# First slot of four chained cross-attention layers: scores ahead of the values, second half of the first keys moved to the second slot

**Trace summary.** How to read it: one execution, slowest core, us unless ns; L and a number is a source line. 1 busy time by engine, 2 the same in 40 slices (tenths; PEclk the granted TensorE clock), 3 DMA queues, 4 the chain that set the end, 5 groups by cost and what they waited for, 6 DMA issues and landing times.

```text
span 1017.7 us, 20133 instructions
## 1 busy us (share of the span) xinstructions
PE 965.1 (95%) x8028; PEld 824.6 (81%) x8028; DVE 728.2 (72%) x1261; ACT 575.1 (57%) x1193; POOL 412.0 (40%) x462
## 2 busy tenths in 40 slices
PE   7999999998889799999999999999999999988997
PEld 5667566555666699998899999999999999878997
DVE  4658899898678668854777666886667766776542
ACT  3456888787676544454554544455445554456442
POOL 3444589898886334310221223232222122264110
PEclk9999999999999999999999999999999999999999
DMA  9302000000000240024322334322221221200000
GB/s 304 97 1 84 1 2 1 1 1 1 2 1 1 58 172 1 1 84 146 104 76 72 103 116 132 120 91 84 84 78 55 77 84 42 84 2 11 22 21 32
DMA packets 31266, 62.30 MB, mean 61 GB/s; under 512 B 4419, under 2 KB 9285, under 8 KB 30533
## 3 DMA queue, kind: packets, MB, share of 16 engines
q1 hardware_dynamic: 31172, 61.02, 18.2%
HBM read 58.91 MB, written 2.10 MB: 60 GB/s over the span
## 4 chain that ended last, share of the span: by engine, by line
PE 73%; POOL 11%; DVE 7%; issue 4%; ACT 4%; DMA 0%; SPq 0%; POOLq 0%; DVEq 0%
PE work L916 11%; PE work L773 6%; PE work L775 6%; PE work L774 6%; PE work L1029 6%; PE scores L773 5%; PE scores L775 5%; PE scores L774 5%; PE work L993 5%; POOL pair L2152 3%; PE work L1011 2%; PE work L700 2%; PE work L635 2%; POOL pair L2155 2%; PE work L533 2%
## 5 line engine op out<-in xcount | busy, mean ns | idle before, releaser
L2108 POOL TENSOR_SCALAR stat<-stat 128x2 f32<-128x2 f32 (+2 forms) x50 | 11.6, 233 | 284.3 <-DVE stat L1163 282.8
L1575 DVE TENSOR_REDUCE smax<-scores 128x16 f32<-128x1024 f32 x32 | 39.2, 1225 | 111.4 <-PE scores L775 111.4
L916 PE MATMUL work<-ctxT,w 128*128 128x128 f32 x960 | 112.6, 275 | 0.2 <-DVE all_values L1560 0.2
L916 PEld LDWEIGHTS work<-ctxT,w 128*128 128x128 f32 x960 | 109.9, 192 | 0.8 <-issue 0.8
L2267 POOL TENSOR_TENSOR probs<-probs,smax 128x1024 f32<-128x1024 f32 x22 | 41.9, 1903 | 120.8 <-DVE smax L1600 120.8
L1977 ACT ACTIVATE all_keys<-work 128x512 fp32r<-128x512 f32 x64 | 38.2, 598 | 76.2 <-PE work L993 76.2
L773 PE MATMUL work<-all_values,pT_l_high 128*128 128x256 f32 x256 | 75.0, 293 | 3.5 <-DVE pT_l_low L1568 3.5
L773 PE MATMUL scores<-all_keys,src_l_high 128*128 128x256 f32 x256 | 74.1, 290 | 0.0
L775 PE MATMUL work<-all_values,pT_l_low 128*128 128x256 f32 x256 | 71.7, 280 | 0.0
L775 PE MATMUL scores<-all_keys,src_l_low 128*128 128x256 f32 x256 | 71.7, 280 | 0.0
L774 PE MATMUL work<-all_values,pT_l_high 128*128 128x256 f32 x256 | 71.7, 280 | 0.0
(11 more groups left out here) (212 smaller groups left out, 3084.9 us busy)
## 6 DMA issues: line engine op xcount, KB each, us to landing
w<-in_l_wk SPq DMA_DIRECT2D x32, 512.0 KB, 4.1
w<-in_l_wv SPq DMA_DIRECT2D x32, 512.0 KB, 5.0
w<-in_l_wq SPq DMA_DIRECT2D x8, 512.0 KB, 5.7
w<-in_l_wo SPq DMA_DIRECT2D x8, 512.0 KB, 6.0
x<-in_x SPq DMA_DIRECT2D x1, 2048.0 KB, 14.6
pair<-in_l_wo SPq DMA_DIRECT2D x4, 512.0 KB, 3.6
out<-x SPq DMA_DIRECT2D x8, 256.0 KB, 2.1
pair<-in_xT SPq DMA_DIRECT2D x1, 1536.0 KB, 8.9
```

The lines of the kernel that those rows point to most:

```text
L916: last = mm(bank[:, h * P:(h + 1) * P], w[:, c, h * K3:(h + 1) * K3], ctxT[:, c, p * P:(p + 1) * P], start=(c == 0), stop=(c == DC - 1))
L1575: v.tensor_reduce(m, s3, X, ALU.max).then_inc(d_lmax, 1)
```

**Timings so far.**

- median of 3 runs: 1018.9 us (1018.63 to 1023.31)
- profiled execution: 1019.49 us, span 1017.7 us
- PE busy: 965.1 us, 95%
- PEld busy: 824.6 us, 81%
- DVE busy: 728.2 us, 72%
- ACT busy: 575.1 us, 57%
- POOL busy: 412.0 us, 40%
- first of 40 slices (25.4 us each), in tenths: PE 7, DVE 4, ACT 3, POOL 3, DMA 9
- chain that ended last: PE 73%, POOL 11%, DVE 7%, issue 4%, ACT 4%

**Reference program.**

```python
def layer0(x, ctx, mask, Wq, Wk, Wv, Wo, gamma, beta, gate):   # 16 heads of 16
    a = layernorm(ctx) * gamma + beta        # the context is normalised, not x
    q, k, v = x @ Wq.T, a @ Wk.T, a @ Wv.T   # split into 16 heads
    s = (q @ k^T) / 4, masked by mask        # 256 x 64 per head and batch
    return x + tanh(gate) * (softmax(s) @ v) @ Wo.T
```

**Patch.** In slot 0 the order on TensorE is now: queries of unit 0, masks, first turn of the scores, transposes of the other 384 context tokens, second turn, values of unit 0 (bank 3), values of unit 1 (bank 2). The keys of the other 384 tokens are made in slot 1, in banks 2 and 3, one half on each side of the second turn of unit 1's scores. ScalarE and GpSimd follow: the key copies and the key diagonal of unit 2 move to slot 1, and the values of unit 1 are read from bank 2. The first transposes of probabilities wait for the copies of the context (d_aT) and no longer for the keys; the values of unit 2 wait until ScalarE has emptied bank 3 of the keys.

```diff
--- before.py
+++ after.py
@@ -558,7 +558,10 @@
                 L = LAYERS[layer]
                 e.wait_ge(s_in[f"l{layer}_wk"], 16)
                 if layer == 0:
+
                     e.wait_ge(d_aT, 2)
+                    e.wait_ge(a_vd, 2)
+                    e.wait_ge(a_qT, 2)
                 else:
                     e.wait_ge(s_in["ctxT"], 16)
                 src, w = aT if layer == 0 else ctxT, w_small[f"{L['name']}_wk"]
@@ -585,9 +588,15 @@
                 e.wait_ge(d_aT0 if u < 2 else d_aT, 2)
 
 
-                e.wait_ge(a_qT, max(u, 1))
-                e.wait_ge(a_vd, u)
-                e.wait_ge(a_rT, u - 2)
+                bank = work[2] if u == 1 else work[3]
+                if u == 1:
+                    e.wait_ge(a_key0, 1)
+                else:
+                    e.wait_ge(a_qT, max(u, 1))
+                    e.wait_ge(a_vd, u)
+                    e.wait_ge(a_rT, u - 2)
+                if u == 2:
+                    e.wait_ge(a_key, 2)
                 if layer > 0:
                     e.wait_ge(s_in["ctxT"], 16)
                     e.wait_ge(a_key, 2 * layer + 2)
@@ -595,7 +604,7 @@
                     e.wait_ge(a_key, 2 * layer + 4)
                 for c in range(DC):
                     for j in range(2):
-                        last = mm(work[3][j * S:(j + 1) * S, 0:D], src[:, c, b * S:(b + 1) * S], w[:, c, :],
+                        last = mm(bank[j * S:(j + 1) * S, 0:D], src[:, c, b * S:(b + 1) * S], w[:, c, :],
                                   start=(c == 0), stop=(c == DC - 1), skip_group_check=True)
                 last.then_inc(pe_v, 1)
 
@@ -627,7 +636,7 @@
                     src = srcT[u % 3]
 
                 if u > 0:
-                    e.wait_ge(a_vd, u + 1)
+                    e.wait_ge(a_vd, u + 1 if u > 1 else 1)
                 if UNITS[u] == (1, 6):
                     e.wait_ge(a_key, 6)
                 for o in range(DC):
@@ -693,7 +702,7 @@
                     e.wait_ge(a_rT, u)
                 if k == 0:
 
-                    e.wait_ge(a_key, 2)
+                    e.wait_ge(d_aT, 2)
                 for half in range(2):
                     e.wait_ge(a_pT, 2 * (k - 1) + half + 1)
                     for q in range(4):
@@ -723,6 +732,9 @@
                 layer, _ = UNITS[u]
                 e.wait_ge(a_pT, 2 * FIRST[u + 1])
                 e.wait_ge(a_vd, u + 1)
+                if u == 0:
+
+                    e.wait_ge(a_key, 1)
 
                 e.wait_ge(a_sT, min(u + 4, NU) - B)
                 e.wait_ge(d_res, u)
@@ -825,10 +837,6 @@
             first_context()
             first_keys()
             queries(0)
-            e.wait_ge(*NORMS["ctx"])
-            for c in range(DC):
-                context(c, work[c])
-            values(0)
             for u in range(NU + 1):
                 tiles, late = [k for k, _, _ in tiles_of(u)] if u < NU else [], late_tiles(u)
                 if len(tiles) == 4:
@@ -869,12 +877,19 @@
                     for k in late:
                         probs_transposed(k)
                     if u == 0:
-                        values(u + 1)
+
+                        e.wait_ge(*NORMS["ctx"])
+                        for c in range(DC):
+                            context(c, work[c])
+                    elif u == 1:
+                        keys(0, 0, work[2])
                     if tiles:
                         both_scores(u, 1)
                     if u == 0:
-                        for o in range(DC):
-                            keys(0, o, work[o])
+                        values(0)
+                        values(1)
+                    elif u == 1:
+                        keys(0, 1, work[3])
                     if B <= u + 2 < NU:
                         source(u + 2)
                     if u == NU:
@@ -1758,13 +1773,14 @@
                     e.wait_ge(pe_av, group_of(FIRST[u - 2]))
                 if layer == 1 and b < 3:
                     e.wait_ge(p_zero, b + 1)
+                bank = work[2] if u == 1 else work[3]
                 for h in range(2):
                     if layer == 1:
 
                         src = work[3][:, 0:D].rearrange("p (q e h m) -> p q e h m", e=2, h=2, m=8)[:, :, :, h, :]
                         dst = flat(vd).rearrange("p (q r m) -> p q r m", r=8, m=8)[:, :, h:8:6, :]
                     else:
-                        src = work[3][:, 0:D].rearrange("p (q h m) -> p q h m", h=2, m=hd)[:, :, h, :]
+                        src = bank[:, 0:D].rearrange("p (q h m) -> p q h m", h=2, m=hd)[:, :, h, :]
                         dst = vd[:, 0:8, h * hd:(h + 1) * hd]
                     last = act(dst, src, ACT.Copy, scale=half_of_row[:, 16 * h:16 * h + 1])
                 last.then_inc(a_vd, 1)
@@ -1896,15 +1912,15 @@
                 else:
                     for k in late:
                         probs_out(k)
+                    if u == 1:
+                        for o in range(DC):
+                            unit_keys(0, o, work[2 + o])
                     if B <= u + 2 < NU:
                         unit_source(u + 2)
                     if u > 0:
                         reciprocals_out(u - 1)
                     if u + 1 < NU:
                         unit_values(u + 1)
-                    if u == 0:
-                        for o in range(DC):
-                            unit_keys(0, o, work[o])
                     if tiles:
                         exponentials(tiles[0])
                     if u + 1 < NU:
@@ -2223,7 +2239,9 @@
                     rstd(("l1", ended[1]), TT)
                 if NU - 3 <= u < NU - 1:
                     rstd(("m2", u - NU + 3), TT)
-                if u + 2 < NU and UNITS[u + 2][0] != 1:
+                if u == 1:
+                    key_diagonal(2)
+                if 0 < u < NU - 2 and UNITS[u + 2][0] != 1:
                     key_diagonal(u + 2)
                 if 2 * B + 2 <= u < 2 * B + 4:
```

**After the run.** New time over old: 0.9978, so close to no change.

The changed kernel takes 1019.05 us (median of 20 runs, 1016.33 to 1024.11), the kernel before 1021.24 us in the 20 runs beside it (1018.11 to 1023.84). The ratio is 0.9978, 95% interval 0.9967 to 0.9988: about 2.2 us faster, between 1.2 and 3.4. The profiled execution took 1018.26 us, with a span of 1016.4.

What follows compares the result with a forecast made beforehand. In the first two slots a chain through all engines, with no engine full, was taken to set the pace, and TensorE later. The gain 2.5 - 1.1 + about 1.0 = 2.4 us gave 1016.5 us, range 1014.8 to 1019.0.

Steps and rivals of the forecast that it cites:

- 2.4 us less than before: End of slot 1 on TensorE: the summed gain, 2.5 - 1.1 + about 1.0 us, handed on once to the later slots.
- within 0.5%: Whole kernel: time within 0.5% of before, chance 0.92; faster by over 0.5% had 0.05, slower by over 0.5% 0.03.
- the 1.0 us from the clock: Slot 1, behind the idle 1.78 us: clock 0.66 over 5 us costs up to 1.7 us; filling the idle time returns most.
- The maxima of the first scores 2.5 us earlier: Slot 0, VectorE: first maxima start near 14.8 us instead of 17.30, and the chain through the exponentials goes 2.5 us earlier.
- Of the keys moved to slot 1, 1.1 us exposed and the rest in the pause: Slot 1, TensorE: the moved keys' 2.85 us fill the idle 1.78 us before the reciprocals' transposes; about 1.1 us is exposed.
- The path to slower: Slot 1: keys at a lowered clock and the bank 3 wait delay unit 2's values and queries; then about 1021 us.

**Why the prediction was right or wrong.**

**The direction and the size of the change held; the absolute time was just missed.** I forecast 2.4 us less than before, 1016.5 us with a range of 1014.8 to 1019.0, and "within 0.5%" with 0.92. The ratio was 0.9978 (0.9967 to 0.9988), 2.2 us less, and the median 1019.05, 0.05 above the range. The step that failed is the base from which the 2.4 us were subtracted. I took the 1018.9 us of three runs as the kernel's time; over 20 runs it was 1021.24, and 1021.24 - 2.4 = 1018.8 would have been 0.2 us from the result. A term of the sum failed too, the 1.0 us from the clock (below). The three runs already lay 4.7 us apart (1018.63 to 1023.31), and in another batch of 23 runs of that kernel the executions at a mean granted clock of 0.995 took 1018.75 us and those at 0.990 took 1023.42. The range left no room for that.

**The main cause: two pauses of TensorE in the first two slots are filled, and the full gain needs both halves of the change.** The landmark is the start of the values of unit 3 on TensorE, behind which both kernels do the same work. In traces without half clock ahead of it, it is at 38.45 and 38.52 us before and at 37.05 and 36.65 after, 1.4 to 1.9 us earlier. In executions of equal mean granted clock the change was 1.65 us faster (at 0.993, 95% interval 0.5 to 2.8) and 1.43 us (at 0.992, 2 and 6 runs). The kernel before has TensorE wait 1.35 us for the context's normalisation and 1.79 us for GpSimd's reciprocals (second trace). In the changed kernel the masks and the first turn of scores stand in the first wait, the keys in the second. Of new waits only small ones come, of 0.21 and 0.40 us. With the scores first alone, the keys still in slot 0, the gain at equal clock was 0.40 us (0.73 at 0.992) and the landmark at 37.81; with the keys moved alone it was 0.78 us slower; together they gave 1.65 us. So the scores alone bring a quarter to a half, and the move of the keys pays only on top of them. Whether it is the only way to the rest stays open: with the keys left in slot 0, the scores first and one exponential put ahead of the keys' copies, the ratio was 0.9982 (0.9969 to 0.9996), not to be told from the change's.

**The maxima of the first scores 2.5 us earlier: the size was off and the chain incomplete.** They started at 15.39 us, not 14.8, 1.9 us earlier than in the first trace of before: unit 0's queries took 3.62 us in that execution against 2.88 in the trace of before, and with the new order the masks, scores and transposes queue behind them, where before VectorE's normalisation had set the start. In a trace with the same order and queries of 2.73 us the maxima started at 14.54. Further down the chain the 2.5 us held: GpSimd's copy of the reciprocals ended at 25.09 us, against 27.43 in the first trace of before and 27.81 in the second. More important, the early maxima alone carry little. With them and the keys in slot 0 the first exponential started at 20.20 us although its input was ready at 17.83, and the second at 22.03, behind unit 1's queries, which wait for the keys' 2.85 us on TensorE. Putting the first exponential ahead of the keys' copies moved it by 2.34 us, and the second not at all. Only with the keys gone from slot 0 did the second start at 20.28. From the context's transposes to the landmark the scores first alone lacked 0.79 us to the change: 0.35 for the order of the copies, 0.44 for the keys' place on TensorE. The Trainium skill, "Perfetto Trace Analysis", section "Tensor Engine Instruction (MATMUL, LD_WEIGHTS)", calls ACT, DVE and GPSIMD strict FIFO; the trace with the scores first alone agrees, the exponential stood ready for 2.37 us behind two copies.

**Of the keys moved to slot 1, 1.1 us exposed and the rest in the pause: right.** With the keys of slot 1 left out of the changed kernel unit 3's values came 1.27 us earlier, though 3.02 us of TensorE's work were replaced by 0.67 us. The rest had stood in the pause.

**About 1.0 us back from the clock: wrong as a term of this change.** The profile of before has TensorE at 0.66 of its full speed from 27 to 32 us, and the half clock there (27.67 to 31.08) cost 1.57 us: from the context's transposes to the landmark it was 27.14 us with it and 25.57 without. But two more traces of the same kernel have a pause of 1.79 and 1.80 us and a granted clock of 1.00 behind it, and so has the trace with the scores first alone, behind 1.79 us. Filling the pause with idle work of 1.56 us gave a ratio of 1.0007 (0.9993 to 1.0021): no gain was seen, and more than 0.7 us is excluded. When the change was timed again, the mean granted clock was 0.9932 with the change and 0.9930 before, 0.0002 x 1019 = 0.2 us. I had read a property of the kernel out of one execution. That the sum of 2.4 us still came near the measured 2.2 is luck: its other terms, 2.5 - 1.1 = 1.4 us, agree with the 1.4 to 1.9 us at the landmark, and the wrong term is within the measurement's uncertainty (1.2 to 3.4 us). How often half clock follows that pause stays open: once in three traces of the kernel before. In the batch with the scores first alone, the keys later alone, four added matmuls and the keys left out, all four, with and without the pause, had a higher mean clock than the kernel before (0.9924 to 0.9933 against 0.9917), so their ratios hold some of that, too.

**The path to slower**, the moved keys at a lowered clock and a wait of unit 2's values until ScalarE has read the keys from their bank: the wait came. TensorE finished the transposes at 26.90 and ScalarE's copy of the keys ended at 26.99, so the values started at 27.05, some 0.15 us late. The clock did not fall in slot 1 in either trace of the change.

**What to carry to other kernels.**

A wait can be filled only by work that stands at that place in the engine's list. Before moving work out of a full stretch, look at what will take its place there: if the next work isn't ready (the keys moved alone), the wait moves with it, and if another engine's list still holds copies of the old work ahead of the critical instruction (the scores moved alone), being early upstream is lost. Read such a chain link by link, by "input ready at" against "started at".

A granted clock under 1.00 in one profiled execution is a sample. Before a sum counts on it, look at a second trace, and take the base and its range from the spread of executions and not from the median of three.

**What the runs showed of the hardware.**

- There are a few stretches of half clock in each execution, at other places and of other length from one to the next: from 263.19 to 266.60 us in the first trace of before, 258.46 to 265.28 in the first trace of the change, 259.74 to 266.56 in the second trace of the unchanged kernel, and none there in its third. The time follows the mean granted clock: in one batch of the kernel before 1018.75 us at 0.995, 1020.54 at 0.993, 1021.90 at 0.992, 1023.42 at 0.990. These are means; the seven executions at 0.993 alone lie between 1018.66 and 1022.02.
- TensorE starts at half speed, and when it comes to full speed differs by execution. The first record of the clock, at full speed, is at 9.70 to 12.86 us in the traces. The same eight passes of unit 0's queries took 2.41 us where it was at 9.70, 2.88 at 10.60, 3.30 at 11.42 and 3.62 at 12.42 and later, and 1.99 us in later slots. (The windows show 1.00 ahead of the first record too; the durations tell better.) The Trainium skill, "TensorE: Matmul & The Clock Gate", section "What's actually happening", says that TensorE is throttled by default until activity releases it, and that the moment is "run-variable"; the traces agree, by 3.2 us. It mattered little before, when VectorE set the start of the transposes (12.36 to 12.94 us in the traces with the old order), and it does after, when they follow the queries (12.78 to 13.66).
